# Attention with split float16 parts: masked scores interleaved with the low parts of the probabilities, two homes for the parts, and two reciprocals for each head

## What was changed

In the last phase VectorE writes the low part of a row block of head h-1 and then masks the same row block of head h, four times, where it did four low parts and then four maskings; a masking now waits for the low part of its own block only. The low part of q, the low part of the output and the second reciprocal come after them. The parts have a second home in the last phase, in the memory of the index scores (`idx`), which is used for every second head. In all phases the row sums are gathered by pairs of row blocks: ScalarE copies two sums with the scale 1/16384 (`SP_`), VectorE takes one reciprocal of both, and GpSimd and VectorE multiply by it; the separate scaling of the reciprocals (L736) is gone. The two reciprocals come after all maskings in phases 1 to 3, and after the third masking and at the end of the body in the last phase.

```diff
--- before.py
+++ after.py
@@ -116,7 +116,7 @@
         rs = sb("rs", [P, TT], F32)
         nmx = sb("nmx", [P, TT], F32)
         esum = sb("esum", [P, TT], F32)
-        erec = sb("erec", [P, TT], F32)
+        esumS = sb("esumS", [P, TT], F32)
         erecS = sb("erecS", [P, TT], F32)
         cT = sb("cT", [P, KT * B], F32)
         scT = cT
@@ -148,7 +148,7 @@
 
         names = """ident_ok causal_ok c_in sc_ok mod_mm mod_ok g_ok g_st
             w_hi w_lo w_lo2 xn_stat xn_sd xn_ok lnT_mm ln_aff ln_hi ln_lo kv_mm kv_hi kv_lo iw_ok
-            qi_mm qi_hi qi_lo logit_mm relu_ok acc_ok q_mm q_hi q_lo score_mm sm_ok exp_ok rec_ok recs_ok pn_hi pn_lo
+            qi_mm qi_hi qi_lo logit_mm relu_ok acc_ok q_mm q_hi q_lo score_mm sm_ok exp_ok sum_ok rec_ok pn_hi pn_lo
             pv_mm o_hi o_lo wo_mm wo_t x2_ok x2_st ga_in dchain mask_ok pscale seen pseen sseen zero_ok zero_st""".split()
         s = {n: sem("a_" + n) for n in names}
         wm_in = [sem(f"a_wm_in{i}") for i in range(6)]
@@ -194,6 +194,24 @@
 
         def block_of(t, k):
             return OFF[t] // P + k
+
+        def pn_of(u, last):
+
+            return idx[:].bitcast(F16).rearrange("p (a n) -> p a n", a=2) if last and u else pn
+
+        def pn_free(eng, part, g, u, last, seen):
+
+            if not last:
+                if isinstance(g, int) and g == 0:
+                    return
+                eng.wait_ge(turned[1 - u][part], turns(g - 1, 1 - u))
+            elif isinstance(g, int) and g == H * (B - 1):
+                eng.wait_ge(turned[1][part], turns(g - 1, 1))
+            elif isinstance(g, int) and g == H * (B - 1) + 1:
+                eng.wait_ge(s["mask_ok"], B)
+            else:
+                eng.wait_ge(turned[u][part], turns(g - 2, u))
+            eng.sem_inc(s[seen])
 
         def turns(g, u):
@@ -325,7 +343,7 @@
                     if part == 0 and not (isinstance(g, int) and g < 2):
                         sp.wait_ge(s["pv_mm"], g - 1)
                         sp.sem_inc(s["sseen"])
-                    sp.dma_start_transpose(pT[:, u, part], pn[:, part, :]).then_inc(turned[u][part], 16)
+                    sp.dma_start_transpose(pT[:, u, part], pn_of(u, b == B - 1)[:, part, :]).then_inc(turned[u][part], 16)
 
             def load_residual(b):
                 if b == 0:
@@ -376,11 +394,12 @@
                 def norm(h, u, b=b):
                     g = H * b + h
                     for i, t in enumerate(ROWS):
-                        pool.wait_ge(s["rec_ok"], 4 * g + i + 1)
-                        if i == 0 and not (isinstance(g, int) and g == 0):
-                            pool.wait_ge(turned[1 - u][HI], turns(g - 1, 1 - u))
-                        pool.sem_inc(s["pseen"])
-                        pool.tensor_scalar(pn[:, HI, span(t)], probs[:, span(t)], erec[:, t:t + 1], SP_,
+                        if i % 2 == 0:
+                            pool.wait_ge(s["rec_ok"], 2 * g + i // 2 + 1)
+                            pool.sem_inc(s["pseen"])
+                        if i == 0:
+                            pn_free(pool, HI, g, u, b == B - 1, "pseen")
+                        pool.tensor_scalar(pn_of(u, b == B - 1)[:, HI, span(t)], probs[:, span(t)], erecS[:, i:i + 1], 1.0,
                                            ALU.mult, ALU.mult).then_inc(s["pn_hi"], 1)
                 heads(pool, norm)
@@ -483,7 +502,10 @@
                     for i, t in enumerate(ROWS):
                         act.wait_ge(s["sm_ok"], 4 * (H * bs + h) + i + 1)
                         act.activation(probs[:, span(t)], probs[:, span(t)], ACT.Exp, scale=-1.0,
-                                       bias=nmx[:, t:t + 1], accum_out=esum[:, t:t + 1]).then_inc(s["exp_ok"], 1)
+                                       bias=nmx[:, t:t + 1], accum_out=esum[:, i:i + 1]).then_inc(s["exp_ok"], 1)
+                        if i % 2:
+                            act.wait_ge(s["exp_ok"], 4 * (H * bs + h) + i + 1)
+                            act.activation(esumS[:, i - 1:i + 1], esum[:, i - 1:i + 1], ACT.Copy, scale=1.0 / SP_).then_inc(s["sum_ok"], 1)
 
                 def body(h, u, bi=bi, bs=bs, o_hi=o_hi, q_hi=q_hi, exps=exps):
                     gi, gs = H * bi + h, H * bs + h
@@ -684,17 +706,17 @@
                 bi, bs = ph, ph - 1
                 do_idx = bi < B
 
-                def p_lo(g, u):
-
-                    for i, t in enumerate(ROWS):
+                def p_lo(g, u, rows=range(TT), last=not do_idx):
+
+                    for i in rows:
+                        t = ROWS[i]
                         dve.wait_ge(s["pn_hi"], 4 * g + i + 1)
                         if i == 0:
-                            dve.wait_ge(s["recs_ok"], g + 1)
-                            if not (isinstance(g, int) and g == 0):
-                                dve.wait_ge(turned[1 - u][LO], turns(g - 1, 1 - u))
                             dve.sem_inc(s["seen"])
-                        dve.scalar_tensor_tensor(out=pn[:, LO, span(t)], in0=probs[:, span(t)], scalar=erecS[:, t:t + 1],
-                                                 in1=pn[:, HI, span(t)], op0=ALU.mult, op1=ALU.subtract).then_inc(s["pn_lo"], 1)
+                            pn_free(dve, LO, g, u, last, "seen")
+                        pn_ = pn_of(u, last)
+                        dve.scalar_tensor_tensor(out=pn_[:, LO, span(t)], in0=probs[:, span(t)], scalar=erecS[:, i:i + 1],
+                                                 in1=pn_[:, HI, span(t)], op0=ALU.mult, op1=ALU.subtract).then_inc(s["pn_lo"], 1)
 
                 def o_lo(h, g):
                     dve.wait_ge(s["o_hi"], g + 1)
@@ -708,32 +730,28 @@
                     dve.scalar_tensor_tensor(out=qT[:, LO, :], in0=PJ[1][:], scalar=SQ / (SX * SW), in1=qT[:, HI, :],
                                              op0=ALU.mult, op1=ALU.subtract).then_inc(s["q_lo"], 1)
 
+                def rec(gs, n):
+                    dve.wait_ge(s["sum_ok"], 2 * gs + n + 1)
+                    dve.reciprocal(erecS[:, 2 * n:2 * n + 2], esumS[:, 2 * n:2 * n + 2]).then_inc(s["rec_ok"], 1)
+
+                def top(gs, i, bs=bs):
+                    t = ROWS[i]
+                    if i == 0 and isinstance(gs, int) and gs == 0:
+                        dve.wait_ge(s["g_st"], 32)
+                    W(dve, s["pn_lo"], 4 * (gs - 1) + i + 1)
+                    dve.wait_ge(s["score_mm"], 4 * gs + settled(i))
+                    dve.sem_inc(s["seen"])
+                    dve.wait_ge(s["mask_ok"], bs + 1)
+                    dve.tensor_tensor_reduce(probs[:, span(t)], SB[i], mask[:, span(t)],
+                                             -SCALE, 3e38, ALU.add, ALU.min, nmx[:, t:t + 1]).then_inc(s["sm_ok"], 1)
+
                 def softmax(h, bs=bs):
 
                     gs = H * bs + h
-
-                    def rec(i):
-                        t = ROWS[i]
-                        dve.wait_ge(s["exp_ok"], 4 * gs + i + 1)
-                        dve.reciprocal(erec[:, t:t + 1], esum[:, t:t + 1]).then_inc(s["rec_ok"], 1)
-
-                    for i, t in enumerate(ROWS):
-                        if i == 0 and isinstance(h, int) and h == 0 and bs == 0:
-                            dve.wait_ge(s["g_st"], 32)
-                        if i == 0:
-                            W(dve, s["pn_lo"], 4 * gs)
-                        dve.wait_ge(s["score_mm"], 4 * gs + settled(i))
-                        dve.sem_inc(s["seen"])
-                        dve.wait_ge(s["mask_ok"], bs + 1)
-                        dve.tensor_tensor_reduce(probs[:, span(t)], SB[i], mask[:, span(t)],
-                                                 -SCALE, 3e38, ALU.add, ALU.min, nmx[:, t:t + 1]).then_inc(s["sm_ok"], 1)
-                        if i >= 2:
-                            rec(i - 2)
-                    rec(2)
-                    rec(3)
-                    dve.wait_ge(s["rec_ok"], 4 * gs + 4)
-                    dve.sem_inc(s["seen"])
-                    dve.tensor_scalar(erecS[:], erec[:], SP_, None, ALU.mult).then_inc(s["recs_ok"], 1)
+                    for i in range(TT):
+                        top(gs, i)
+                    rec(gs, 0)
+                    rec(gs, 1)
 
                 def body(h, u, bi=bi, bs=bs, p_lo=p_lo, o_lo=o_lo, q_lo=q_lo, softmax=softmax):
                     gi, gs = H * bi + h, H * bs + h
@@ -749,17 +767,21 @@
                         o_lo(h - 2, gs - 2)
                     softmax(h)
 
-                def last_body(h, u, bs=bs, p_lo=p_lo, o_lo=o_lo, q_lo=q_lo, softmax=softmax):
+                def last_body(h, u, bs=bs, p_lo=p_lo, o_lo=o_lo, q_lo=q_lo, top=top, rec=rec):
                     gs = H * bs + h
                     if isinstance(h, int) and h == 0:
                         q_lo(0)
-                    else:
-                        p_lo(gs - 1, 1 - u)
-                    softmax(h)
+                    for i in range(TT):
+                        if not (isinstance(h, int) and h == 0):
```

(5 more changed lines are left out.)

## The computation

```python
def _L0_attn_ref(x, wq_idx, wk_idx, w_iw, wq, wk, wv, wo):
    ...
    logits = jax.nn.relu(jnp.einsum('bthd,bsd->bhts', qi, ki))
    I = jnp.einsum('bth,bhts->bts', iw, logits)
    ...
    I = jnp.where(causal, I, NEG)
    vals, idx = jax.lax.top_k(I, TOPK)
    valid = vals > NEG / 2
    q = (x @ wq).reshape(B, S, H, hd)
    ...
    scores = jnp.einsum('bthd,btkd->bhtk', q, k_sel) * hd ** (-0.5)
    scores = jnp.where(valid[:, None], scores, NEG)
    p = jax.nn.softmax(scores, axis=-1)
    o = jnp.einsum('bhtk,btkd->bthd', p, v_sel)
    return o.reshape(B, S, H * hd) @ wo
...
h = _layernorm(x, axis=-1) * (1 + ca) + sa
x = x + ga * _L0_attn_ref(h, ...)
h = _layernorm(x, axis=-1) * (1 + cb) + sb
x = x + gb * _L0_ffn_ref(h, ...)
```

## The kernel as it stood

| | before |
|---|---|
| measured time, median of 3 | 2010.07 us |
| the profiled execution's own time | 2009.29 us |
| its span | 2007.5 us |
| TensorE busy | 1819.3 us (91%) |
| VectorE busy | 1441.6 us (72%) |
| ScalarE busy | 896.4 us (45%) |
| GpSimd busy | 523.1 us (26%) |
| low parts of the probabilities, L696, x256 | 123.7 us, 543 ns each |
| exponentials, L485, x256 | 140.6 us, 550 ns each |
| high parts of the probabilities, L383, x256 | 132.0 us, 536 ns each |

### One profiled run, no edit

How to read it: one execution, slowest core, us unless ns; L and a number is a source line. 1 busy time by engine, 2 the same in 40 slices (tenths; PEclk the granted TensorE clock), 3 DMA queues, 4 the chain that set the end, 5 groups by cost and what they waited for, 6 DMA issues and landing times. The chain is left out here.

```text
span 2007.5 us, 42033 instructions
## 1 busy us (share of the span) xinstructions
PE 1819.3 (91%) x13408; PEld 1127.7 (56%) x13408; DVE 1441.6 (72%) x3080; ACT 896.4 (45%) x1759; POOL 523.1 (26%) x634
## 2 busy tenths in 40 slices
PE   7568599999999899988896899999999999999995
PEld 6234266655665466635544444588787877874442
DVE  4866888878887788887835454577777777777776
ACT  3133355515552355524423433465666656663331
POOL 0930022102110111102200660233333333325540
PEclk9789799999999999999997999999999999999998
DMA  9490033304331433314511773588888787857755
GB/s 351 160 380 11 17 63 65 66 31 91 65 65 27 95 65 66 73 59 87 92 51 54 271 252 110 201 291 281 283 284 289 280 286 282 290 209 235 261 195 178
DMA packets 260565, 326.87 MB, mean 163 GB/s; under 512 B 177544, under 2 KB 179080, under 8 KB 253328
## 3 DMA queue, kind: packets, MB, share of 16 engines
q1 hardware_dynamic: 236432, 185.47, 32.1%
q0 software_dynamic: 24064, 140.52, 19.5%
HBM read 216.87 MB, written 67.13 MB: 141 GB/s over the span
## 5 line engine op out<-in xcount | busy, mean ns | idle before, releaser
L1756 PE MATMUL fb<-tiles,wp 128*128 128x256 f16 (+3 forms) x3456 | 331.4, 255 | 12.8 <-DVE rhf L1559 10.9
L383 POOL TENSOR_SCALAR pn<-probs,erec 128x512 f16<-128x512 f32 (+3 forms) x256 | 132.0, 536 | 755.7 <-DVE erec L718 755.7
L1756 PEld LDWEIGHTS fb<-tiles,wp 128*128 128x128 f16 (+1 forms) x3456 | 298.2, 106 | 41.3 <-DVE rhf L1559 18.1
L1696 PE MATMUL fb<-wide,wp 128*128 128x512 f16 x1056 | 239.0, 384 | 4.7 <-DVE wp L1486 4.7
L1486 DVE SCALAR_TENSOR_TENSOR wp<-raw,wp 128x2816 f16<-128x2816 f32 (+1 forms) x92 | 203.1, 2208 | 51.6 <-ACT wp L1287 51.6
L485 ACT ACTIVATE probs<-probs,nmx 128x512 f32<-128x512 f32 (+3 forms) x256 | 140.6, 550 | 137.7 <-DVE nmx L728 137.5
L795 PE MATMUL PJ<-hT,wide 128*128 128x512 f16 x768 | 177.5, 383 | 19.7 <-DVE iw L598 19.7
L795 PE MATMUL PJ<-hT,wq 128*128 128x512 f16 x768 | 178.7, 383 | 1.7 <-ACT rl L417 1.7
L1696 PEld LDWEIGHTS fb<-wide,wp 128*128 128x128 f16 x1056 | 104.2, 99 | 132.2 <-issue 5.8
L1287 ACT ACTIVATE wp<-raw 128x2816 f16<-128x2816 f32 (+1 forms) x92 | 167.6, 1822 | 13.9 <-DMA raw<-in_w13s 13.9
L795 PE MATMUL LG<-kiT,qiT 128*128 128x128 f16 (+3 forms) x672 | 122.7, 311 | 51.8 <-issue 22.2
(11 more groups left out here) (227 smaller groups left out, 2834.6 us busy)
## 6 DMA issues: line engine op xcount, KB each, us to landing
raw<-in_w13s SPq DMA_DIRECT2D x44, 512.0 KB, 4.4
sorted_scratch<-xr SPq DMA_DIRECT2D x20, 1024.0 KB, 13.3
tiles<-sorted_scratch SPq DMA_DIRECT2D x32, 512.0 KB, 4.4
expert_scratch<-yb SPq DMA_DIRECT2D x32, 512.0 KB, 3.6
raw<-in_w2s SPq DMA_DIRECT2D x44, 256.0 KB, 2.9
xt<-in_x SPq DMA_DIRECT2D x20, 256.0 KB, 4.8
wo<-in_wmod SPq DMA_DIRECT2D x4, 1024.0 KB, 10.8
oT<-in_wqi SPq DMA_DIRECT2D x4, 1024.0 KB, 7.7
```

The source lines that it names most:

```text
L383: pool.tensor_scalar(pn[:, HI, span(t)], probs[:, span(t)], erec[:, t:t + 1], SP_, ALU.mult, ALU.mult).then_inc(s["pn_hi"], 1)
L1696: ins = pe.matmul(bank[slot][:], wp13[:, wslot_, a, a0:a0 + P], hT[:, c, k, blk(b)], start=(i == 0), stop=(i == 11))
L1756: ins = pe.matmul(HB[ct][0:m, g, 0:w], wp13[:, u, a, a0:a0 + m], xT[:, u, c * KT + k, 0:w], start=(n == 0), stop=(n == 11))
```

## Timing with the edit

Change in run time: +1.0%.

| | before | after |
|---|---|---|
| measured time, median | 2009.15 us (4 runs, 2007.93 to 2011.53) | 2028.87 us (4 runs, 2027.27 to 2032.99) |
| the profiled execution's own time | 2009.29 us | 2028.68 us |
| its span | 2007.5 us | 2027.0 us |
| TensorE busy | 1819.3 us | 1827.5 us |
| VectorE busy | 1441.6 us | 1406.1 us |

The ratio is 1.0101, with a 95% interval of 1.0082 to 1.0120: the change makes the kernel 1% slower. VectorE has 35.5 us less to do and ScalarE 28.8 us more, and neither sum tells the outcome.

What follows compares the result with a forecast made beforehand. TensorE was taken to bound phases 1 to 3 (no change), the loop through VectorE and ScalarE the last phase: +2.2 and about -1.1 us a head, +1.1 for 15 repeats, some 16 us, giving 2026 us, 8 in 10 between 2014 and 2033.

Steps and rivals of the forecast that it cites:

- 16 us forecast for the last phase: Last phase, 16 heads: a net +1.1 us for each of 15 repeats, some 16 us in all.
- The loop of a head: Last phase: one head, 7.06 us between first maskings, runs through VectorE and ScalarE in their program order.
- 1.3 us of low parts: Last phase: three of the four low parts now stand between the maskings, about 1.3 us.
- 1.04 us of waits and lost overlap: Last phase, between the maskings: three more bubbles of 0.28 us plus lost overlap, 0.84 + 0.2 us.
- From high q to the next head's first masking: Last phase, second part of a head: 4.13 us lose three low parts and gain a reciprocal, about -1.1 us.
- The bubbles: Last phase: each masking waits for the low part right ahead of it, three more waits of 0.28 us.
- About +1.1 us for each of 15 repeats: Last phase, each head: +2.2 us up to high q and about -1.1 us after it, net +1.1 us.
- TensorE's idle time grows and absorbs nothing: Last phase: TensorE idles more but hides none of the added time, since the loop passes through VectorE and ScalarE.
- 15 repeats: Last phase, 16 heads: the +1.1 us of one head read from the timeline counts 15 times, some 16 us.
- TensorE is the limit in phases 1 to 3, so I count them as nothing: 48 of 64 heads, TensorE busy 214.60 of 220 us: fewer VectorE operations and two small ScalarE ones change nothing.

## Looking back

### Why the prediction was right, and where it was not

The kernel became 19.7 us slower (2009.15 to 2028.87 us, ratio 1.0101, interval 1.0082 to 1.0120). The prediction was 2026 us, slower, between 2014 and 2033. Direction and main mechanism were right. That the number came within 3 us is partly luck: of the 16 us forecast for the last phase the profile shows 10.3, and 4.4 us in phases 1 to 3, 1.0 between the phases and 4.0 behind the last head were forecast as nothing.

**The main cause is the order of VectorE's work in the last phase: each masking stands right behind the low part that it must wait for.** With the same instructions and each low part one block further ahead, the kernel took 2015.4 us, and the last phase 105.4 us from its first head's first masking to its last head's, against 121.5 us with the change and 111.1 us before. With the order of the last phase undone whole (four low parts, four maskings, two reciprocals) and everything else of the change kept, it took 2015.4 us too, so the order costs 11.5 to 13.5 us of the 19.7, the lower figure when each kernel is taken against the kernel before measured beside it.

**The loop of a head, said to go through maskings, exponentials, high q on ScalarE and VectorE's low parts: right.** High q (the high part of the next head's q) was said to move from 2.93 us behind the first masking to about 5.1 us; it moved to 4.87 us. The terms named for it add up to more than was written, though: the last masking's 1.83 us, 1.3 us of low parts and 1.04 us of waits and lost overlap make 4.2 us for its start, not its end. It started at 3.66 us. The kernel before had held it back for a reciprocal that waited for ScalarE: in a variant with the four maskings in a row and the reciprocals behind them it started 1.30 us after the first. From high q to the next head's first masking about 3.0 us were forecast, and 3.0 to 3.3 us measured. The bubbles (VectorE's idle time between a low part and the masking that waits for it), set at 0.28 us each, are 0.21 to 0.28 us in the timeline. With high q alone moved ahead of the last exponential on ScalarE the kernel took 2019.5 us, with a bubble still ahead of every masking, which shows that ScalarE's program order was part of the loop.

The page of the Trainium skill called VectorE: DVE Perf Modes says in its section "The DRAIN you can't avoid", of a row of copies, that a semaphore after each costs nothing extra. The runs here disagree where the next instruction waits for that semaphore: with the wait the masking started 0.21 to 0.28 us after its low part had ended, and some 0.08 us before the end of the low part in front of it when the one that it waits for stood further back. The measurement decides.

**"About +1.1 us for each of 15 repeats": right in size, in part for another reason.** Behind the first three, twelve steps from head to head went from 7.18 to 8.29 us on average, +1.11. But the steps of the loop as it was summed measure 7.90 and 8.13 us in turn, where the kernel before had 7.06 and 7.34: only +0.8. The rest comes from four heads of 8.8 to 9.1 us, by a mechanism that the prediction did not have. It said that TensorE's idle time grows and absorbs nothing; it did more harm than that. The mean granted clock of TensorE over these twelve steps fell from 1.00 to 0.93. The timeline after the change, in one of the long heads:

```profile
946.44 2.46 PE L817 MATMUL SC<-kT,qT 128*128 128x512 f16 x9 [2.12 <-DVE qT L730]
...
949.33 3.18 PE L817 MATMUL PJ<-hT,wq 128*128 128x512 f16 x12
...
952.35 1.84 PE L913 MATMUL OB<-pT,vv 128*128 128x128 f16 x30
...
954.32 0.60 ACT L494 ACTIVATE oT<-OB 128x512 f32 x1 [0.90 <-PE OB L913]
955.19 0.69 DVE L723 SCALAR_TENSOR_TENSOR oT<-OB,oT 128x512 f32 x1 [1.04 <-ACT oT L494]
...
957.18 0.69 DVE L745 CUSTOM_DVE_ANT_0 probs<-SC,mask 128x512 f32<-128x512 f32 x1 [0.29 <-DVE idx L718]
```

After 2.12 us without work TensorE's nine score matmuls took 2.46 us instead of 1.47 us, most of them at the lower of its two clocks (1.2 GHz, where the full one is 2.4 GHz; the mean granted clock from 946.4 to 948.9 us was 0.57). Two heads earlier the full clock had followed 2.14 us without work, so this one idle time alone does not decide it. The product with v then ended late, ScalarE's high part of the output waited 0.90 us for it, VectorE's low part 1.04 us for that, and the head took 9.13 us. Such long heads came four times, 9.13 us three times and 8.77 us once; against the 8.13 us of the heads in their place earlier in the phase they cost 3 x 1.0 + 0.6 = 3.6 us. In the three variants with a shorter loop (the low parts one ahead, high q early, the order undone) the clock over the steady heads was 1.00. The Trainium skill, on its page TensorE: Matmul & The Clock Gate, section "HAM oscillation — how this bites in real kernels", describes a matmul kernel in which the waits between bursts, there for DMA, bring the clock back down again and again. The traces here agree, with waits for VectorE in their place and 0.93 against 1.00.

**"15 repeats": wrong in its parts.** From the first head to the last the last phase grew by 10.3 us, not 16. The three steps behind its first masking took 24.98 us before and 22.02 us after, and the kernel before ran its first heads at a mean clock of 0.85 (0.96 after); the steady head read from the timeline didn't stand for them. Most of this difference is none of the change's doing: with the copies of phases 1 to 3 doubled and the last phase as in the change, these three steps took 24.48 us at a clock of 0.85. In return 4.0 us were lost behind the last head, which the prediction left out. The low parts of head 14 now end during the maskings of head 15, so their transposes landed later. TensorE's product with v for that head started 6.86 us behind the last head's first masking instead of 4.30 us, and it ran at the lower clock, 3.25 us for 30 matmuls against 1.85 us before.

**"TensorE is the limit in phases 1 to 3, so I count them as nothing": this step failed.** They grew by 4.4 us, and the stretches between them by 1.0 us. TensorE was the limit by a slack of only a few tenths of a microsecond: in the kernel before VectorE had the low part of the index q ready 0.4 to 0.9 us ahead of the logits. The two copies on ScalarE, 0.20 us each with a wait behind the readout, moved the high part of the index q from 2.92 us behind the first masking to 3.4 us in one head and 3.7 us in the next. There its low part on VectorE ended at 491.25, and TensorE's logits started at 491.39, 2.72 us behind the start of the projection ahead of them instead of 2.60 us. Every second head took 10.31 us (10.41 in phase 1) instead of 10.11. With the four reciprocals of before back on VectorE and no copies, all heads took 10.11 us again; with the copies doubled and nothing else changed they took 10.30 and 10.40 us and the kernel 2037.9 us, against 2028.9 us.

**The reciprocals saved on VectorE bought nothing**: VectorE was busy for 35.5 us less, but the reciprocals had been done in time in which it waited for ScalarE (47.5 us of idle time before L718), and it now waits there for the copies, 77.5 us before L735. That idle time is off the path as long as the reciprocal holds nothing up. Where one held the last masking up for 0.82 us, with the low parts and maskings each in a row, the kernel took 2035.2 us.

Whether the second home of the parts is worth anything by itself stays open: it was kept in all runs.

### What to carry to other kernels

Two operations of one in-order engine of which the second waits for the first belong at least one other operation apart: with each low part one block further ahead the same instructions took 16 us off 16 heads here, some 3.6 us of it through the clock. When an engine that isn't the limit gets extra small operations, look at what it hands next to the one that is, and with how much slack; from 500 to 600 us after the change TensorE reads as busy for 99.97 of 100 us, and still it lost 0.1 us in each head. And a loop that lengthens beyond TensorE's own work may also lose its clock, so that TensorE comes back onto the path.

### What the runs showed of the hardware

- A VectorE operation that waits for the semaphore of the one right ahead of it started 0.21 to 0.29 us after that one's end; where it had nothing to wait for in the one ahead, the two overlapped by 0.07 to 0.08 us. That makes about 0.3 us for each such pair.
- A 128x2 copy on ScalarE took 0.20 us. An exponential with a row sum is followed by a readout of that sum, 0.19 us on the same engine. Without the copy the next operation started 0.10 us before the readout had ended (941.62 + 0.19 = 941.81, next at 941.71); with it 0.14 us after (944.68 + 0.19 = 944.87, next at 945.01): about 0.24 us for each copy on the chain.
- The same nine score matmuls took 1.47 us at the full clock and 2.46 us where it had fallen to a mean of 0.57, and within one phase the clock went to and fro from head to head: heads of 7.90 and 9.13 us followed each other three times.
- Parts that no kernel here changed, the start up to the first masking (225.3 to 230.2 us) and the mixture of experts (924.3 to 927.4 us from its first `fb<-wide,wp` matmuls to the end), differed by some 5 and 3 us between the profiled executions. The two kernels without the copies have the two shortest times of the latter (924.3 and 924.7 us), so it isn't settled that this part is chance alone.
